# Layernorm scales by Newton steps on VectorE, expert sort moved ahead, earlier first maxima, output bias added in the last attention block

## The diff under test

In stages b and c the square root of ScalarE and the reciprocal go; VectorE takes an integer first guess of the inverse root and three Newton steps, 12 operations of 128x4 (steps 0 to 11) after the one that adds epsilon, spread between its other work. Those of the first four tiles stand between the first four subtractions for the context keys. The index transposes, the one-hot and the prefix matmuls of the sort move to just before the wait for x; its 23 other operations go two by two into the steps of stage c. `mp`, `mm` and `mst` get space of their own, so the first maxima no longer wait for the q and k parts to be stored, and TensorE waits for the ones in `Vg` only before block 0. The bias of e is multiplied by the gate and added to `X` in the last attention block, so each tile of e takes one VectorE operation where it took two; bn_aggr runs one tile later.

```diff
+        mp = sb("mp", [P, 4 * G, NCH])
+        mm = sb("mm", [P, 4, 2, PAIRS])
+        mst = sb("mst", [P, 4, 2, MR, PAIRS])
...
+        sb("to_QS1", [P, 7880], F32, early)
+        by_expert = sb("by_expert", [P, 3, C], F32, early)
+        hot_e, ranks, totals = (by_expert[:, k, :].rearrange("p (e c) -> p e c", e=E) for k in range(3))
...
-            root(b_sqrt(0), quad(0))
...
-                if s == 0:
-                    root(b_sqrt(1), quad(1))
-                if s == 4:
-                    root(b_sqrt(2), quad(2))
-                if s == 8:
-                    root(b_sqrt(3), quad(3))
-                if s >= 8 and s % 4 == 0 and s // 4 - 2 < 4:
-                    root(c_sqrt(s // 4 - 2), quad(s // 4 - 2))
...
+            v.wait_ge(pairs_in, 32)
+            v.wait_ge(rows_made, 3)
+            v.tensor_copy(idx_f[:, :], idx_in[:, :]).then_inc(idx_ready, 1)
+            v.wait_ge(sides_mm, 1)
+            v.tensor_tensor(out=hot_e, in0=out_bank[0][:, 0:PC].unsqueeze(1).to_broadcast([P, E, PC]),
+                            in1=count_to[:, 0:E].unsqueeze(2).to_broadcast([P, E, PC]), op=ALU.is_equal).then_inc(hot_e_ready, 1)
+            v.tensor_copy(pair_w[:, :], out_bank[0][:, PC:2 * PC])
+            v.wait_ge(ranks_mm, 1)
+            v.tensor_copy(by_expert[:, 1, :], out_bank[1][:, 0:C])
+            link(v.tensor_copy(by_expert[:, 2, :], out_bank[1][:, C:2 * C]))
...
+            C_ROOTS = [10, 12, 16, 20]
...
+            def sort_step(m):
+
+                if m == 0:
+                    ins = v.tensor_tensor_scan(attn[:, 0, :], ones[:, 0:1].to_broadcast([P, C]), by_expert[:, 2, :], 0.0, ALU.mult, ALU.add)
+                elif m == 1:
+                    ins = v.tensor_copy(of_e[:, :], run[:, :, PC - 1])
...
+                elif m == PLACED:
+                    v.scalar_tensor_tensor(out=place_u[:, :], in0=slot_lo[:, :], scalar=float(J), in1=slot_hi[:, :], op0=ALU.mult, op1=ALU.add).then_inc(place_ready, 1)
+                    return
+                elif m == 19:
+                    ins = v.tensor_tensor(out=past, in0=tile_e.unsqueeze(2).to_broadcast([P, J, E]), in1=ends[:, :].unsqueeze(1).to_broadcast([P, J, E]), op=ALU.is_ge)
+                elif m == 20:
+                    ins = v.tensor_reduce(tile_e, past, AX, ALU.add)
+                elif m == 21:
+                    ins = v.tensor_scalar(tile_w[:, :], tile_e, float(E - 1), float(WE), ALU.min, ALU.mult)
+                else:
+                    ins = v.tensor_scalar(pair_w[:, :], pair_w[:, :], gates[:, 3:4], None, ALU.mult)
+                link(ins)
...
+            def newton(n, k, m):
+
+                cols = quad(k)
+                var, y, t = lnv[:, cols], rs[n][:, cols], nw[:, cols]
+                after(newton_at[0])
+                if m == 0:
+                    ins = v.tensor_scalar(t.bitcast(I32), var.bitcast(I32), 1, None, ALU.arith_shift_right)
+                elif m == 1:
+                    ins = v.tensor_scalar(y.bitcast(I32), t.bitcast(I32), -1.0, float(0x5F3759DF), ALU.mult, ALU.add)
+                elif m == 11:
+                    v.scalar_tensor_tensor(out=nm[n][:, cols], in0=mv[:, cols, 0], scalar=-1.0, in1=y, op0=ALU.mult, op1=ALU.mult).then_inc(scaled[n], 1)
+                    return
+                elif m % 3 == 2:
+                    ins = v.tensor_tensor(out=t, in0=y, in1=y, op=ALU.mult)
+                elif m % 3 == 0:
+                    ins = v.scalar_tensor_tensor(out=t, in0=t, scalar=-0.5, in1=var, op0=ALU.mult, op1=ALU.mult)
+                else:
+                    ins = v.scalar_tensor_tensor(out=y, in0=t, scalar=1.5, in1=y, op0=ALU.add, op1=ALU.mult)
+                newton_at[0] = steps(ins)
+
+            def begin_newton(k):
+                newton_at[0] = steps(v.tensor_scalar(lnv[:, quad(k)], mv[:, quad(k), 1], LN_EPS, None, ALU.add))
...
-            ask_scale(quad(0), 1.0, LN_EPS)
+            begin_newton(0)
             for k in range(2 * 4):
                 blk, c = divmod(k, CC)
                 n = min(4, CT - 4 * blk) * P
                 cols = slice(blk * QB, blk * QB + n)
                 v.wait_ge(ck_p0, k + 1)
                 v.tensor_tensor(out=CP[:, 1, c, cols].bitcast(F32R), in0=tr_bank[k % 4][:, 0:n], in1=CP[:, 0, c, cols], op=ALU.subtract).then_inc(ck_p1, 1)
-                if k == 0:
-                    take_scale("b", b_sqrt(0), quad(0))
+                if k < 4:
+                    for m in range(3 * k, 3 * k + 3):
+                        newton("b", 0, m)
             for t in range(4, 8):
                 n = first_stats(t)
             after(n)
-            ask_scale(quad(1), 1.0, LN_EPS)
+            begin_newton(1)
...
+                def root_step(m):
+
+                    if s in (0, 4, 8):
+                        newton("b", s // 4 + 1, m)
+                    elif s in C_ROOTS:
+                        newton("c", C_ROOTS.index(s), m)
...
-            v.wait_ge(updated["b"], NT)
-            v.wait_ge(pairs_in, 32)
-            v.wait_ge(rows_made, 3)
-            v.tensor_copy(idx_f[:, :], idx_in[:, :]).then_inc(idx_ready, 1)
...
-            link(v.tensor_scalar(tile_w[:, :], tile_e, float(E - 1), float(WE), ALU.min, ALU.mult))
-
-            v.wait_ge(ck_out, 16 * 2)
-            all_parts_out(v)
...
+                if 0 <= done < NT and 2 * done < 23:
+                    sort_step(2 * done)
+                    if 2 * done + 1 < 23:
+                        sort_step(2 * done + 1)
+                if s in (3, 7):
+                    after(n_new_mv)
+                    begin_newton(s // 4 + 2)
+                if s + 1 in C_ROOTS:
+                    after(n_old_mv)
+                    begin_newton(C_ROOTS.index(s + 1))
...
+            for t in range(NT):
+                v.scalar_tensor_tensor(out=X[:, t, :], in0=b_pr[:, :], scalar=gates[:, 2:3], in1=X[:, t, :], op0=ALU.mult, op1=ALU.add)
             normalise_out(BLOCKS - 1)
...
-            for s in range(NT + 1):
+            for s in range(NT + 2):
                 if s < NT:
                     v.wait_ge(ph["e", "out_mm"], s + 1)
-                    n_sum = steps(v.tensor_tensor(out=tmp[s % U][:, :], in0=out_bank[s % U][:, 0:C], in1=b_pr[:, :], op=ALU.add))
-                if s:
-                    after(n_new)
-                    n_stat = steps(v.bn_stats(bn[:, s % U, :], X[:, s - 1, :]))
-                if s < NT:
-                    after(n_sum)
-                    v.sem_inc(updated["e"], 1)
-                    n_new = steps(v.scalar_tensor_tensor(out=X[:, s, :], in0=tmp[s % U][:, :], scalar=gates[:, 2:3], in1=X[:, s, :],
-                                                         op0=ALU.mult, op1=ALU.add))
-                if s:
+                    v.scalar_tensor_tensor(out=X[:, s, :], in0=out_bank[s % U][:, 0:C], scalar=gates[:, 2:3], in1=X[:, s, :],
+                                           op0=ALU.mult, op1=ALU.add).then_inc(updated["e"], 1)
+                if 0 <= s - 2:
                     after(n_stat)
-                    n_mv = steps(v.bn_aggr(mv[:, s - 1, :], bn[:, s % U, :]))
-                if s >= 6 and s % 4 == 2:
+                    n_mv = steps(v.bn_aggr(mv[:, s - 2, :], bn[:, (s - 2) % U, :]))
+                if 0 <= s - 1 < NT:
+                    v.wait_ge(updated["e"], s)
+                    n_stat = steps(v.bn_stats(bn[:, (s - 1) % U, :], X[:, s - 1, :]))
+                if s >= 7 and s % 4 == 3:
                     take_scale("f", f_sqrt(s // 4 - 1), quad(s // 4 - 1))
-                if s and s % 4 == 0:
+                if s >= 5 and s % 4 == 1:
                     after(n_mv)
                     ask_scale(quad(s // 4 - 1), 1.0, LN_EPS)
...
+            pe.wait_ge(idx_ready, 1)
+            pe.transpose(out_bank[0][:, 0:PC], idx_f[:, :], ident[0:PC, 0:PC])
+            pe.transpose(out_bank[0][:, PC:2 * PC], wts_in[:, :], ident[0:PC, 0:PC]).then_inc(sides_mm, 1)
+            pe.wait_ge(hot_e_ready, 1)
+            mm2(out_bank[1][:, 0:C], tri, by_expert[:, 0, :])
+            mm2(out_bank[1][:, C:2 * C], ones, by_expert[:, 0, :]).then_inc(ranks_mm, 1)
...
-            pe.wait_ge(idx_ready, 1)
-            pe.transpose(sc_ps[0][:, 0:PC], idx_f[:, :], ident[0:PC, 0:PC])
-            pe.transpose(sc_ps[0][:, PC:2 * PC], wts_in[:, :], ident[0:PC, 0:PC]).then_inc(sides_mm, 1)
-            pe.wait_ge(hot_e_ready, 1)
-            mm2(sc_ps[1][:, 0:C], tri, attn[:, 0, :])
-            mm2(sc_ps[1][:, C:2 * C], ones, attn[:, 0, :]).then_inc(ranks_mm, 1)
...
-            pe.wait_ge(vones_ready, 1)
             for i in range(-2, BLOCKS):
+                if i == 0:
+                    pe.wait_ge(vones_ready, 1)
```

More of the change, by code:

```diff
@@ L113, in build @@
         lns = sb("lns", [P, NT])
+        nw = sb("nw", [P, NT])
         rs = {n: sb(f"rs_{n}", [P, NT]) for n in "abcf"}
@@ L227, in build @@
         raw = sb("raw", [P, 4, G, D + 1], F32, att)
-        mp = sb("mp", [P, 4 * G, NCH], F32, att)
-        mm = sb("mm", [P, 4, 2, PAIRS], F32, att)
```

(63 more changed lines are left out.)

## The computation

```python
x = x + tanh(g_xattn[0]) * _L0_xattn_ref(_layernorm(x), ctx, mask, ...)  # "a": project, add gathered rows
x = x + tanh(g_ffn[0]) * _L0_ffn_ref(_layernorm(x), ...)                 # "b": base + 8 gated LoRA experts
x = x + tanh(g_xattn[1]) * _L1_xattn_ref(_layernorm(x), ctx, ...)        # "c": qkv, 16 heads, 3649 keys, "e": proj
x = x + tanh(g_ffn[1]) * _L1_ffn_ref(_layernorm(x), ...)                 # "f": top-2 of 8 experts, sorted rows
def _layernorm(x, eps=1e-05):
    return (x - mean(x)) / sqrt(var(x) + eps)
# _L1_ffn_ref: order = argsort(flat_e, stable=True); tok = order // top_k; ...
```

## The kernel as it stood

| | |
|---|---|
| median of 3 runs | 1690.3 us (1687.57 to 1705.58) |
| the profiled execution | 1693.1 us, span 1691.0 us |
| PE busy | 1577.7 us (93%) |
| DVE busy | 1370.0 us (81%) |
| ACT busy | 1134.4 us (67%) |
| chain that ended last | PE 76%, DVE 13%, ACT 7%, DMA 2%, issue 2% |

### One profiled run, no edit

The page is one execution under the profiler, slowest core; times in us unless marked ns, Lnnn a source line. Parts: engine busy times, 40 slices in busy tenths (PEclk is TensorE's granted clock), DMA queues, the critical chain, the costliest instruction groups (busy, mean ns, idle before and its releaser), DMA issues.

```text
span 1691.0 us, 27458 instructions
## 1 busy us (share of the span) xinstructions
PE 1577.7 (93%) x10223; PEld 779.2 (46%) x10223; DVE 1370.0 (81%) x2665; ACT 1134.4 (67%) x2238; POOL 145.6 (9%) x174
## 2 busy tenths in 40 slices
PE   3799799999999999999999999999999999859993
PEld 2668554444444444444444444444444443247772
DVE  5764699999999999999999998999999992055555
ACT  3453201788888888888888887878888888944331
POOL 0300250000000000000000000000000000005561
PEclk9867755999999999999999999999999999989997
DMA  6411601200000030000003000000510000012224
GB/s 189 162 42 51 206 1 25 55 11 1 11 1 11 1 77 11 1 11 1 11 1 77 9 3 11 1 11 1 130 31 10 1 1 1 1 53 71 76 74 171
DMA packets 51887, 68.29 MB, mean 40 GB/s; under 512 B 21218, under 2 KB 32612, under 8 KB 51748
## 3 DMA queue, kind: packets, MB, share of 16 engines
q1 hardware_dynamic: 44444, 53.06, 11.0%
q0 software_dynamic: 5536, 12.35, 2.3%
q10 hardware_dynamic: 1776, 1.14, 0.3%
HBM read 43.39 MB, written 22.87 MB: 39 GB/s over the span
## 4 chain that ended last, share of the span: by engine, by line
PE 76%; DVE 13%; ACT 7%; DMA 2%; issue 2%; SPq 0%; POOL 0%; ACTq 0%; DVEq 0%; POOLq 0%
PE pv_ps L1338 24%; PE sc_ps L1325 17%; PE mx_ps L1300 16%; DVE mp L1007 8%; PE mx_ps L1149 8%; ACT PX L702 5%; PE sc_ps L1149 4%; PE pv_ps L1149 2%; PE mx_ps L1297 1%; DMA X<-in_x 1%; PE mx_ps L1309 1%; PE sc_ps L1420 1%; PE mx_ps L1347 1%; PE sc_ps L1168 1%; DMA attn<-y_d 0%
## 5 line engine op out<-in xcount | busy, mean ns | idle before, releaser
L1007 DVE TENSOR_REDUCE mp<-mx_ps 128x1 f32<-128x512 f32 x1792 | 1105.6, 682 | 52.9 <-PE mx_ps L1300 47.3
L702 ACT ACTIVATE PX<-sc_ps 128x512 f32<-128x512 f32 x1798 | 931.7, 603 | 218.2 <-PE sc_ps L1325 217.3
L1325 PE MATMUL sc_ps<-QS,KB 50*128 50x512 f32 x1798 | 591.4, 436 | 3.6 <-ACT PX L702 1.2
L1300 PE MATMUL mx_ps<-KB,QS 48*128 48x512 f32 x1792 | 573.2, 477 | 17.2 <-ACT raw L688 7.4
L1338 PE MATMUL pv_ps<-PX,Vg 128*32 128x512 f32 (+1 forms) x3712 | 499.5, 607 | 6.6 <-ACT PX L702 6.5
L1325 PEld LDWEIGHTS sc_ps<-QS,KB 50*128 50x128 f32 x1798 | 274.9, 184 | 292.1 <-ACT PX L702 276.3
L1300 PEld LDWEIGHTS mx_ps<-KB,QS 48*128 48x128 f32 x1792 | 278.3, 193 | 269.8 <-DVE mp L1007 197.5
L1338 PEld LDWEIGHTS pv_ps<-PX,Vg 128*32 128x32 f32 (+1 forms) x3712 | 75.6, 108 | 144.5 <-issue 103.1
L523 POOL COPY Vg<-V 128x256 f32<-128x256 f32 (+1 forms) x32 | 12.1, 389 | 947.0 <-PE pv_ps L1338 947.0
L738 ACT ACTIVATE GE<-mx_ps 128x1024 f32<-128x1024 f32 x39 | 39.9, 1024 | 47.7 <-PE mx_ps L1149 47.7
L543 POOL DMA_INDIRECT XG<-xn_d,slot_tok x39 | 42.0, 1078 | 331.2 <-DMA xn_d<-xn 319.7
(11 more groups left out here) (202 smaller groups left out, 1018.1 us busy)
## 6 DMA issues: line engine op xcount, KB each, us to landing
KB<-k_parts SPq DMA_DIRECT2D x56, 128.0 KB, 2.9
k_parts<-PB SPq DMA_DIRECT2D x8, 512.0 KB, 4.3
q_parts<-PB SPq DMA_DIRECT2D x8, 512.0 KB, 5.0
QS<-q_parts SPq DMA_DIRECT2D x32, 128.0 KB, 2.5
KB<-k_parts SPq DMA_DIRECT2D x56, 64.0 KB, 3.1
k_parts<-CP SPq DMA_DIRECT2D x2, 1664.0 KB, 8.4
X<-in_x SPq DMA_DIRECT2D x1, 2048.0 KB, 16.5
QS<-q_parts SPq DMA_DIRECT2D x32, 64.0 KB, 2.4
```

Source lines behind the costliest of these rows:

```text
L702: act.activation(PX[(KT * i + kt) % PR][0:r, h, :], score_bank[n][0:r, :], ACT.Exp, scale=D ** -0.5).then_inc(exp_done, 1)
L1007: v.reduce_max(mp[:, 4 * t + q, c:c + 1], bank, AX).then_inc(mx_red, 1)
L1300: ins = pe.matmul(bank, QS[qb][row, j, t * P:(t + 1) * P].bitcast(F32R), KB[g % 2][row, j, c * CH:c * CH + CH].bitcast(F32R), start=True, ...
L1325: pe.matmul(score_bank[n][0:r, :], KB[g % 2][row, j, kt * P:kt * P + r].bitcast(F32R), QS[qb][row, j, :].bitcast(F32R), start=True, stop=T ...
```

## On the chip

Run time went down by 1.4%.

The changed kernel took 1690.05 us as the median of 20 executions, the kernel before 1689.62 us (20 executions, 1684.76 to 1705.58). The equal medians hide two levels. Nine executions of the changed kernel took 1663.56 to 1667.4 us (the short level), one took 1687.87 us and ten took 1692.24 to 1696.65 us (the long level). The comparison leaves those ten out as disturbed, and its ratio is 0.9856 with a 95% interval of 0.9823 to 0.9889. So the changed kernel is 1.4% faster in about half of its executions and no faster in the other half. The mean granted clock is 0.953 or 0.954 in the nine and 0.929 to 0.934 in the ten.

What follows compares the result with a forecast made beforehand. The attention is untouched; ahead of it the sort holds the kernel. The sum: 1690.3 - 11 (first maximum) - 2.5 (stage e) - 0.5 (table loads) + 4.5 (start of b) = 1681 us, range 1665 to 1690.

Steps and rivals of the forecast that it cites:

- The first maxima: Join of stage c and attention: with both waits gone VectorE's first maximum runs near 191.6 us, not 202.63; 11 us off.
- The clock in b: TensorE in stage b: clock expected to fall again as Newton steps load VectorE; if it held, up to 15 us more.
- The strongest way to a slower kernel: Stage b: later, thinner start keeps the clock low from the first step, Newton operations lengthen steps; about 1695 us, slower 0.04.
- The start of b: Twelve dependent Newton operations end behind the fourth context subtraction; scales near 76.5 us, first transposes later, 4 to 5 us back.
- Stage e: VectorE's two additions held TensorE up a little; last product and row scaling should both move up by 2.5 us.
- The attention: From about 290 to 1485 us, untouched; the change can only shift its start and shorten what stands on either side.

## Review

### Why the prediction was right on the join and wrong on the clock

**The main cause.** The change is worth 29.0 us in the profiled execution, 1691.0 to 1662.0 us of span, and it is worth that in about half of the executions only: nine of 20 took 1663.56 to 1667.4 us, ten took 1692.24 to 1696.65 us, and so the medians are equal (1689.62 us before, 1690.05 us after). The largest part is TensorE's clock in stage b. Before, it stood at half from 96 us to 144 us. In the short executions it stays at 1.00 there (but for 3.4 us in one of two traces), because the two table loads of ScalarE in the fifth step of b, 1.28 us each, are gone. From the first transposes of b to the last write of stage c by VectorE it is 96.69 us instead of 114.04 us, 17.35 us less. The second part is the join between stage c and the attention, where 11.06 us of waiting for the sort are gone.

With the table loads alone put back, by one unused square root, TensorE waited 1.35 us again, the clock fell to half and the first maximum came 18.74 us later; none of 4 executions was under 1691 us. With all roots of b and c back, and the rest as changed, 4 executions took 1678.68 to 1688.56 us, with a median of 1680.93 us against 1687.08 us of the kernel before: what is left is 6.2 us, near the 11 us of the join less the 3 us that stage e costs. No execution with the loads took less than 1678.68 us (40 of the kernel before and these 8). Of 34 executions without them, 15 took 1662.14 to 1669.63 us. No run put the sort or the other waits of the join back; that part is read from the traces.

**The range and the forecast.** I forecast 1681 us, within 1% of before as the likeliest. The comparison gave 0.9856 (0.9823 to 0.9889), which is faster by over 1%, a case that I gave 0.27. The forecast lies between the two levels, where no execution is: the nearest of the 20 took 1687.87 us. Only four of the 20 lie in my range of 1665 to 1690 us, six are shorter by up to 1.4 us and ten are longer. That the ratio, times 1689.62 us, comes to 1665.3 us and so just into the range is luck. I came to 1681 us because I expected the clock to fall again.

**The first maxima, predicted -11 us: right.** The forecast was that without the sort and the wait for the ones in `Vg` VectorE would begin its first maximum right behind stage c. From VectorE's last copy of values in stage c to that maximum it was 12.67 us and is 1.61 us, 11.06 us less, and with the roots put back it was still 1.60 us. All of it arrives at the start of the attention: from the first maximum to the first turned maxima it took 77.16 us before and 77.15 us after. The 23 sort operations fit into stage c, whose steps still take 2.87 us.

**The clock in b, predicted to fall again: the step that failed.** I reasoned that Newton steps load VectorE at the point where the table loads had stalled ScalarE, so that TensorE would stop as long. In the short executions it waited 0.20 and 0.85 us with work in between, where it had stood still for 1.37 us at a stretch, and the clock held. I had priced that at up to 15 us; it is 17.35 us. So the long wait was the table loads' doing, and the load on VectorE did not take its place.

**The strongest way to a slower kernel: about half of the executions take its time.** I named a clock that stays low from the first step of b, with 1695 us and a chance of 0.04 for over 1% slower. Ten of the 20 executions took 1692.24 to 1696.65 us. One execution at that level was profiled, of the changed kernel with only stage e undone, 1694.0 us: granted clock 0.50 from 75 us until 154 us, where stage c was under way, steps of 4.54 us, first maximum at 201.85 us. So in it the 11 us of the join are paid back by about as much. From the first transposes of b to VectorE's last copy of stage c it took 123.17 us, 9.1 us more than in the kernel before, whose clock had been at 1.00 from 82 to 96 us; and b began 1.1 us later. That the ten executions are of the same kind is likely from their times and clocks (0.929 to 0.934), and not shown by a trace of each.

**Why the two levels occur is open.** The long level does not need the Newton chain at the start of b: with that scale alone back on ScalarE, three of six executions took 1691.02 to 1695.25 us. With one Newton iteration instead of three, five of six took 1661.17 to 1671.21 us and one 1692.43 us, too few to tell from chance, and in the profiled long execution the clock had been down since 69 us and did not fall in a Newton step. What is shown is that the same products behind the same wait of 0.96 us were followed by a rise at 84.4 us in one execution and by none in another. A fall can differ likewise: in both traces of the changed kernel TensorE waited 0.88 us near 124 us, and the clock fell for 3.4 us in one of them only. The kernel before has longer executions too, six of 20 at 1695.53 to 1705.58 us; none of them was traced. The Trainium skill, "TensorE: Matmul & The Clock Gate", Part 1, says that the clock's monitor runs on freely and doesn't start with the kernel, so that the moment of the rise varies between runs of one kernel. No run here can show the monitor; in seven traces the moment lay between 81.6 and 85.1 us, and in one execution the rise did not come before 154 us.

**The start of b, predicted 4 to 5 us later: right in sign, too large.** I had put the twelve dependent operations behind each other and behind four subtractions. Stage b began 1.26 us later, with the statistics ready 0.58 us sooner (69.86 instead of 70.44 us), so the chain cost 1.8 us. With that first scale alone back on ScalarE, b began 1.8 to 2.0 us sooner, which agrees. The four context subtractions on VectorE, 0.69 us each, started every 1.07 us with three Newton operations hidden in each gap, and the scales were ready at 74.3 us instead of the 76.5 us that I had added up: the term was mis-sized.

**Stage e, predicted -2.5 us: wrong in sign.** I expected stage e to end sooner because VectorE has one operation a tile less. From ScalarE's last copy of an attention output to the last group of rows scaled for the experts it took 29.58 us instead of 26.79 us. With stage e alone put back it took 26.50 us. VectorE did lose the work and waits up to 1.49 us for TensorE's product now. But TensorE, at 1.08 us a tile, already set the pace in most tiles before. The statistics and the request for the scales now come a step later, ScalarE waits for them ahead of normalising rows (2.20 us idle where it was 1.76 us), and the transposed copies behind that in its order come late: TensorE waits 0.94 and 1.27 us for them. The way from the request to these waits is read from the traces; that stage e as a whole costs about 3 us is shown by the run.

**The attention, predicted untouched: nearly.** It took 1205.26 us in the trace before and 1200.89 us after. At least 1.7 us of the 4.4 us are not the change's doing, as the second trace of the changed kernel took 1202.62 us. Another 1.8 us are one block: in the trace before, the granted clock was 0.83 from 1043 to 1053 us and that block took 76.97 instead of 75.2 us, and the other traces have such blocks in other places.

### What to carry to other kernels

Price a stall of TensorE by what stands behind it, not by its own length: here a stall of 1.4 us came before 48 us at half the clock and cost 17 us, and one unused activation brought both back. Before calling an operation cheap because another engine hides it, look at the order of the engine that waits for it, as in stage e, where saving VectorE 0.4 us a tile and asking one step later cost 3 us. Read all executions and not one trace: a median of 1690.05 us can be made of 1664 and 1693 us, and one trace shows only one of the two.

### What the runs showed of the hardware that I had not expected

- TensorE stayed at half its clock while its records show it busy without a gap: in the execution of 1694.0 us it was busy 60 of 60 us from 85 to 145 us at a granted clock of 0.50, and the clock rose at 154 us, when the products of stage c had begun. The page of the Trainium skill "TensorE: Matmul & The Clock Gate", Part 1, says that the clock goes up once the engine has been busy for a while; the measurement disagrees if busy is read as the profile's busy time.
- Short drops of the clock come at the turn between attention blocks, in different blocks in each trace: a block took 79.3 to 79.5 us instead of 75.2 us in three traces, and one took 76.75 to 76.97 us in four (two of them among the three). The last block took 64.92 instead of 61.00 us in two.
- A table load took 1.28 us, and the next activation began 1.29 us after the load did (90.35 and 91.64 us in the trace before), with no wait ahead of it. The Trainium skill, "ScalarE: Activation LUTs", section "What ACT_TABLE_LOAD costs", has 1283 ns for the load, which agrees, and about 1380 ns more to drain, which did not show here.
